# A two-layer decoder in one kernel: the first experts' gather, sums, norm, transpose and store, set into the first 18 slots of the third phase

## The chip, the cores and the metric

The kernel runs on one core of a Trainium2 chip. The metric is device time in microseconds (us), one launch from start to end. The engines have names of their own in the profile: PE is TensorE (matrix products and transposes), DVE is VectorE, ACT is ScalarE, POOL is GpSimd and SP is SyncE, which here only starts transfers. Every engine works through its own list of instructions in order; the lists are tied together by semaphores alone. So an instruction that waits also holds back everything behind it on its engine.

## The reference

Two decoder layers, each with three sublayers and a layer norm after every sum with the input (16 batches of 256 tokens with 256 features, float32):

```python
x = _layernorm(x + _L0_attn_ref(x, ...))
x = _layernorm(x + _L0_xattn_ref(x, ctx_1024, ctx_1024, ...))
x = _layernorm(x + _L0_ffn_ref(x, ...))
x = _layernorm(x + _L1_attn_ref(x, ...))
x = _layernorm(x + _L1_xattn_ref(x, ctx_1024, ctx_1024, ...))
x = _layernorm(x + _L1_ffn_ref(x, ...))
```

The six are a selective scan, a cross attention, 7 routed experts with a shared one, a causal attention with latent keys, a second, causal attention over the context, and 8 experts. The change touches the end of the third line (`_L0_ffn_ref`: the results of a token's two experts are added with their weights to the shared expert's result and the input, then normalised) and the start of the fourth.

## The kernel before, in words

The program is written as four phases, one after the other. At the end of each phase every engine waits for all that the phase still has under way, and only then goes on to the next.

**Second phase, the first experts.** Tokens are sorted by expert into 70 tiles of 128 (`TILES0`). A tile's results go from `y` by SP to the tensor `sorted_y` in device memory (L1472). When the last has landed, the end part begins, which I call the tail; it goes over the 16 batches `b`:

- POOL (L1429 to L1440): four indirect transfers (gathers) fetch the rows of `sorted_y` that belong to the batch's 256 tokens, two experts each, into `got`, 128x256 at a time. There are buffers for 4 batches, so the gathers of batch `b` wait for the sums of batch `b - 4`.
- DVE (L1314 to L1340): four weighted sums into `x_sum`, mean and variance, and then, in the same turn, the subtraction and scaling (the norm) of batch `b - 1`.
- ACT (L1399 to L1408): the reciprocal root as exp(-0.5 ln), which loads two function tables per batch, and the copy of the transposed batch from a PSUM bank to `x3T`.
- PE (L1213 to L1218): four 128x128 transposes of the normed batch.
- SP (L1473 to L1477): stores of the batch (`scratch_x3`) and of its transpose (`scratch_x3T`).

**Third phase, two attentions.** `slots()` (L1562) walks over 20 iterations of 16 slots (`NS`). In iteration `g` the first attention of batch `g` begins at slot 5; its later parts, and the second attention, follow in the iterations after. All five engine lists are written along these slots, and a slot `n` of iteration `g` holds for each engine what that engine does there. In iteration 0 the slots before 5 are empty, and the others hold only batch 0's part: query, key and value products (slots 5, 7, 8), scores with their largest (10 and 11), the context's values and keys (12 to 14), the second scores of heads 0 to 3 (15) and, in iteration 1, of heads 4 to 7 (slot 1); slot 2 there starts with the product of probabilities and values (`g_values`, L1637).

Ahead of the slots stand, in the kernel before, the parts that need no batch: SP starts the loads of the weights (L2119 to L2130: `kdown` and others, `fold_in` in two transfers of 1 MB, the context, the first two batches of `x3` and `x3T`); POOL fills constants and copies `kdown` (L2060 to L2070); PE and DVE multiply, head by head for 8 heads, two weight matrices into one (`fold`, L1691 to L1700 and L1890 to L1894), with two PSUM banks in turn. Batch 0's query product needs all 8 heads.

Of the kernel before, what the change touches and what calls it, by code (L numbers as in the profile page):

```python
# [7 lines left out]
FP32 = mybir.dt.float32  # L8
# [24 lines left out]
FH = HID1 // P  # L33
EPS = 1e-5
# [48 lines left out]
def program(nc, a, out, scratch_q, scratch_o, scratch_s, scratch_v, scratch_b, scratch_x2, scratch_x2T, scratch_x3,  # L83
            scratch_x3T, scratch_x5, sorted_x, sorted_y):
    ctx = ExitStack()
    with ctx:
# [118 lines left out]
        def first_phase():  # L205
# [641 lines left out]
            retire({name: 4 * BATCH for name in ("in_proj", "bc", "abs", "relu", "skip", "v_padded", "valued")})  # L847

# [4 lines left out]
        class Places:  # L853
# [4 lines left out]
            def __init__(self, sb, pre, n_experts, n_tiles, room, marks=None):  # L858
# [18 lines left out]
                self.y_index = new("y_index", [P, K], U32)  # L877
# [137 lines left out]
        def second_phase():  # L1015


            tiles = ExitStack()

            def sb(name, shape, dt=FP32):  # L1020
                return tiles.enter_context(nc.sbuf_tensor(name, shape, dt))

# [4 lines left out]
            E, N = E0 + 1, TILES0  # L1027
            w1_hi, w1_lo = split("w1_0", [P, E, FT, D])
            w2_hi, w2_lo = split("w2_0", [P, E, FT, D])
            w1_raw, w2_raw = sb("w1_0raw", [P, 4, FT, D]), sb("w2_0raw", [P, 4, FT, D])  # L1030
            tokens = sb("tokens0", [P, BATCH, FT, T])
            x_sum = sb("x_sum0", [P, BATCH, TT, D])
            biases = sb("biases0", [P, 2, E, D], F32R)
            biases_raw = x_sum[:, BATCH // 2:, :, :].rearrange("p b t d -> p (b t d)").rearrange("p (l e d) -> p l e d", l=2, e=E)
# [7 lines left out]
            x_tiles = sb("x0_tiles", [P, 4, D])  # L1042
# [7 lines left out]
            share = [sb(f"share0{i}", [P, ROWS]) for i in range(2)]  # L1050
            mean, rstd, stats = sb("mean0", [P, BATCH, TT, 2]), sb("rstd0", [P, BATCH, TT]), sb("stats0", [P, TT, 6])
            x3T = [x_tiles[:, 2 * i:2 * i + 2, :] for i in range(2)]
            places = Places(sb, "m", E0, N, x_sum[:, BATCH // 2:, :, :].rearrange("p b t d -> p (b t d)"))
# [37 lines left out]
            def tensor_program():  # L1091
# [121 lines left out]
                for b in range(BATCH):  # L1213
                    k = X[b % 2]
                    pe.wait_ge(S("normed0"), TT * b + TT)
                    pe.wait_ge(*k.free)
                    turn(k, x_sum[:, b, :, :]).then_inc(S("x3_turned"), 1)
                    k.free = S("x3T"), b + 1  # L1218

            def vector_program():  # L1220
# [90 lines left out]


                ln = S("ln_m")
                for b in range(BATCH + 1):  # L1314
                    if real(b):
                        dve.wait_ge(S("x2_added"), BATCH)
                        dve.wait_ge(S("share0"), 3)
                        dve.wait_ge(S(f"gotm{b % 4}"), 64 * (b // 4 + 1))
                        for k in range(2):
                            for tt in range(TT):  # L1320
                                at = TT * b + tt
                                if k:
                                    dve.wait_ge(ln, 10 * b + tt + 1)
                                v.scalar_tensor_tensor(x_sum[:, b, tt, :], got[(2 * at + k) % 16], share[k][:, at:at + 1], x_sum[:, b, tt, :],
                                                       ALU.mult, ALU.add).then_inc(ln, 1)
                        dve.wait_ge(ln, 10 * b + 4)
                        for tt in range(TT):
                            v.bn_stats(stats[:, tt, :], x_sum[:, b, tt, :]).then_inc(ln, 1)
                        dve.wait_ge(ln, 10 * b + 6)
                        for tt in range(TT):  # L1330
                            v.bn_aggr(mean[:, b, tt, :], stats[:, tt, :]).then_inc(ln, 1)
                    if real(b - 1):
                        dve.wait_ge(S("rstd_m"), b)
                        for tt in range(TT):
# [1256 lines left out]
```

## Time and profile before

| | us |
|---|---|
| three runs: lowest, median, highest | 3538.15, 3561.35, 3563.61 |
| the profiled execution's own time | 3541.97 |
| its span, first to last instruction | 3540.7 |
| end of the experts' last result store to the phase's end (the tail) | 2063.6 to 2157.5 |
| third phase's loads, constants and folding | 2157.5 to 2185.5 |
| iteration 0 of the slots, up to `g_values` of batch 0 | 2185.6 to 2213.6 |

Times inside the execution count from its first instruction. In the timeline a row is: start, duration, engine, line, operation, output<-inputs, count, and in brackets how long the engine had been idle and what ended it. In the grouped views a row gives the busy time and mean of all instructions of a line. Granted clock is TensorE's: 0.50 means its lower level of 1.2 GHz, 1.00 the full 2.4 GHz.

### The profile page before, as it was taken

To read this page: it belongs to the slowest core of one execution; us is meant where nothing else is said; L and a number is where in the kernel's file an instruction comes from. 1 tells how busy PE (TensorE), PEld (TensorE's weight loads), DVE (VectorE), ACT (ScalarE), POOL (GpSimd) and SP (SyncE) were. 2 spreads that over 40 slices of the span, in tenths; PEclk is the share of its full clock that TensorE was granted. 3 is DMA by queue.
4 is the path that set the end of the run, shared out by engine and by line. 5 is a ranking of instruction groups with operands and counts; after the bars stand their busy time and mean duration, and the time that the engine had idled before them with its cause. 6 is when DMAs were issued, how large, how long until landed. Compare 5 with 4: busy or idle time off the path is not lost.

```text
span 3540.7 us, 51112 instructions
## 1 busy us (share of the span) xinstructions
PE 2758.9 (78%) x17814; PEld 1896.2 (54%) x17814; DVE 2388.1 (67%) x3928; ACT 1809.6 (51%) x4193; POOL 1414.2 (40%) x929
## 2 busy tenths in 40 slices
PE   4788898888888888887669935788888888738980
PEld 3345455544445554444348933566666666627980
DVE  3999999989989998998556553445545455523336
ACT  3566666656666665664436452244453444423435
POOL 2565555556555555655103552112122122241006
PEclk8888898989889898898779965899999999869995
DMA  2033331233332223332224344334344443334224
GB/s 76 30 66 63 66 67 44 57 63 66 69 66 64 45 60 63 66 66 51 39 85 129 121 147 134 80 84 101 89 102 99 95 107 73 89 119 129 78 69 139
DMA packets 303743, 288.35 MB, mean 81 GB/s; under 512 B 78244, under 2 KB 274996, under 8 KB 300420
## 3 DMA queue, kind: packets, MB, share of 16 engines
q1 hardware_dynamic: 290534, 249.68, 29.2%
q0 software_dynamic: 12960, 35.41, 3.4%
q8 instruction: 149, 2.44, 0.3%
q14 instruction: 100, 0.82, 0.1%
HBM read 197.70 MB, written 87.29 MB: 80 GB/s over the span
## 4 chain that ended last, share of the span: by engine, by line
PE 48%; DVE 27%; issue 6%; ACT 5%; DMA 3%; POOL 3%; SPq 1%; DVEq 0%; POOLq 0%; ACTq 0%
DVE hs L487 9%; PE bank L337 6%; PE bank L175 3%; PE bank L183 3%; DVE nmaxC L508 3%; DVE hs L498 2%; DVE topX L1866 2%; PE bank L1785 2%; PE bank L2241 2%; PE bank L2243 2%; PE bank L2242 2%; PE bank L1679 1%; DVE probsC L513 1%; PE bank L1660 1%; PE bank L377 1%
## 5 line engine op out<-in xcount | busy, mean ns | idle before, releaser
L712 POOL TENSOR_TENSOR hs<-u,b_all 128x1024 f32<-128x1024 f32 x256 | 607.0, 2371 | 543.9 <-DVE hs L487 339.9
L487 DVE TENSOR_TENSOR_SCAN hs<-dA,hs 128x1024 f32<-128x1024 f32 x256 | 678.1, 2649 | 65.0 <-ACT dA L586 43.8
L337 PE MATMUL bank<-hs,ident 128*128 128x512 f32 x1024 | 577.3, 693 | 2.0 <-DVE hs L498 2.0
L586 ACT ACTIVATE dA<-delta,w_A_log 128x255 f32<-128x255 f32 x1024 | 433.7, 506 | 81.0 <-DVE hs L487 80.7
L595 ACT ACTIVATE bank<-bank,nmaxC 128x256 f32<-128x256 f32 x512 | 228.3, 446 | 333.8 <-DVE nmaxC L508 333.8
L498 DVE TENSOR_TENSOR hs<-hs,bank 128x1024 f32<-128x1024 f32 x256 | 312.5, 1221 | 25.5 <-DVE hs L487 0.5
L337 PEld LDWEIGHTS bank<-hs,ident 128*128 128x128 f32 x1024 | 203.2, 220 | 168.9 <-issue 155.1
L330 PE MATMUL bank<-bc,consts 96*128 96x256 bf16 x256 | 77.1, 302 | 165.6 <-DVE hs L498 165.0
L508 DVE TENSOR_REDUCE nmaxC<-bank 128x2 f32<-128x512 f32 x256 | 165.2, 685 | 52.2 <-PE bank L290 52.1
L513 DVE TENSOR_TENSOR probsC<-bank,keepT 128x512 f32<-128x512 f32 x256 | 164.2, 683 | 31.3 <-PE bank L298 31.0
L1866 DVE TENSOR_REDUCE topX<-bank 128x3 f32<-128x384 f32 x256 | 130.0, 551 | 72.5 <-PE bank L1650 72.3
L2450 POOL DMA_INDIRECT w_raw<-sorted_y,y_index x64 | 63.3, 989 | 258.9 <-DMA sorted_y<-y_tile 239.7
L289 PE MATMUL bank<-k_packed,q_packed 96*128 96x256 bf16 x512 | 133.6, 292 | 17.9 <-DMA k_packed<-scratch_q 10.0
L330 PEld LDWEIGHTS bank<-bc,consts 96*128 96x128 bf16 x256 | 25.4, 100 | 223.1 <-DVE hs L498 136.8
L154 POOL TENSOR_TENSOR rstdG<-rstdG,root 128x2 f32<-128x2 f32 x16 | 11.1, 695 | 331.0 <-DVE rstdG L148 331.0
L1982 ACT ACTIVATE probsX<-bank 128x384 f32<-128x384 f32 x256 | 114.3, 505 | 50.2 <-PE bank L1663 50.2
L1660 PE MATMUL bank<-q_packed,k_packed 96*128 96x256 bf16 (+1 forms) x512 | 121.6, 250 | 21.7 <-ACT probsG L1988 17.6
L365 PE MATMUL bank<-xT_in,w_in_w 128*128 128x256 f32 x512 | 124.9, 388 | 15.2 <-DMA w_out_w<-in_out_wT 12.8
L290 PE MATMUL bank<-hide,consts 128*128 128x256 bf16 x512 | 133.2, 291 | 0.0
L1911 DVE TENSOR_TENSOR attG<-attG,sumG 128x512 f32<-128x512 f32 x16 | 11.1, 692 | 177.4 <-ACT sumG L1993 177.4
L298 PEld LDWEIGHTS bank<-q_packed,k_packed 96*128 96x128 bf16 x512 | 53.0, 109 | 140.3 <-issue 70.4
L2362 DVE COPY y_tile<-bank 128x256 f32<-128x256 f32 x71 | 30.1, 424 | 142.9 <-PE bank L2243 142.9
(463 smaller groups left out, 7625.1 us busy)
## 6 DMA issues: line engine op xcount, KB each, us to landing
b_all<-scratch_b SPq DMA_DIRECT2D x64, 512.0 KB, 3.8
sorted_y<-y_tile SPq DMA_DIRECT2D x141, 128.0 KB, 1.7
scratch_q<-q_parts SPq DMA_DIRECT2D x96, 128.0 KB, 2.0
q_packed<-scratch_q SPq DMA_DIRECT2D x96, 128.0 KB, 4.7
scratch_q<-k_parts SPq DMA_DIRECT2D x96, 128.0 KB, 7.2
k_packed<-scratch_q SPq DMA_DIRECT2D x96, 128.0 KB, 5.2
x_tile<-sorted_x SPq DMA_DIRECT2D x71, 128.0 KB, 2.0
ctxT<-in_ctxT SPq DMA_DIRECT2D x32, 256.0 KB, 6.4
```

The costliest lines, as they stand in the source:

```text
L289: nc.tensor.matmul(dst, q_packed[b % 2][:, h, q * P:(q + 1) * P], k_packed[b % 2][:, h, :], start=True, stop=False)
L290: i = nc.tensor.matmul(dst, identb, hide[b % 2][:, q, :], start=False, stop=True)
L337: i = nc.tensor.matmul(Y[half].t[:, :], ident[:, :], flat(hs[(g - 1) % 3][:, 2 * half:2 * half + 2, :]), start=state == 0, stop=state == N ...
L487: nc.vector.tensor_tensor_scan(flat(h[:, :, :]), flat(dA[g % 2][:, :, :]), flat(h[:, :, :]), 0.0, ALU.mult, ALU.add).then_inc(S("scanned"), 1)
L498: nc.vector.tensor_tensor(h[:, :, :], h[:, :, :], CB[g % 2].t[:, 0:T].unsqueeze(1).broadcast_to([P, DT, T]), ALU.mult).then_inc(S("multipl ...
L508: nc.vector.tensor_reduce(nmax[:, :, j], halves(HB[j % 2].t[:, :]), AX.X, ALU.max, negate=True).then_inc(S("nmax"), 1)
L513: nc.vector.tensor_tensor(probs[(16 * a_ + j) % 7][:, :, :], halves(HB[j % 2].t[:, :]), keepT[a_ % 2][:, :, :], ALU.mult).then_inc(S("prob ...
L586: i = nc.scalar.activation(dA[(g + 1) % 2][:, d, 1:], delta[b % 2][:, d, 1:], ACT.Exp, scale=A[:, d, (g + 1) % NS:(g + 1) % NS + 1])
L595: i = nc.scalar.activation(k.t[:, q * T:(q + 1) * T], k.t[:, q * T:(q + 1) * T], ACT.Exp, bias=nmax[:, q, h:h + 1], accum_out=sums[:, q, h ...
L712: nc.gpsimd.tensor_tensor(hs[(g + 2) % 3][:, :, :], u[b % 2][:, :, :], b_all[:, (g + 2) % 8, :].unsqueeze(1).broadcast_to([P, DT, T]), ALU ...
L1660: nc.tensor.matmul(k.t[:, at:at + n], k_packed[b % 2][:, h, c * P:(c + 1) * P], q_packed[b % 2][:, h, q0:T], start=True, stop=False)
L1866: nc.vector.tensor_reduce(top[s][:, :, at], k.t[:, 0:T + P].rearrange("p (k n) -> p k n", k=3), AX.X, ALU.max, negate=True).then_inc(S("to ...
```

## The change

The tail is cut out of the second phase's five engine programs and put into five functions (`tensor_rest`, `vector_rest`, `scalar_rest`, `gpsimd_rest`, `sync_rest`), which `third_phase` receives. `step_of(n, g)` numbers the first 18 slots 0 to 17, and each engine calls its function at the head of such a slot, ahead of what the slot held before: POOL gathers batch `step`; DVE sums batch `step` and norms batch `step - 1`; ACT does the root of batch `step` and copies the transpose of batch `step - 2`; PE transposes, and SP stores, batch `step - 2`. Waits inside the functions are as before, save that the transposes use the last two PSUM banks and that the stores of batches 0 and 1 have semaphores of their own.

The phase's end now stands right behind the experts' last store, and the third phase's loads start there. The loads of `x3` and `x3T` for batches 0 and 1 move to slots 2 and 3, behind the wait for their stores; the constants on POOL to slot 3; the folding to slots 3 and 4, four heads each. At slot 1 of iteration 1 SP waits for the whole rest (`first_done`) before it stores a blank row and goes on, since the buffers `x_sum` and `got` now share memory (`joint`) with the second attention's packed keys and queries.

The five engine programs in the lower half of the diff are those of the third phase:

```diff
+            def step_of(n, g):
+                return NS * g + n if NS * g + n < BATCH + 2 else -1
...
-                for b in range(BATCH):
-                    k = X[b % 2]
+            def tensor_rest(step):
+                b = step - 2
+                if real(b):
+                    k = PS[6 + b % 2]
                     pe.wait_ge(S("normed0"), TT * b + TT)
                     pe.wait_ge(*k.free)
                     turn(k, x_sum[:, b, :, :]).then_inc(S("x3_turned"), 1)
...
+            def gpsimd_rest(b):
+                if b == 0:
+                    for i in range(3):
+                        pool.wait_ge(S(f"y0_store{i}"), 16 * len(range(i, N, 3)))
+                if real(b):
                     if b >= 4:
                         pool.wait_ge(S("ln_m"), 10 * (b - 4) + 4)
...
+            def sync_rest(step):
+                b = step - 2
+                if real(b):
+                    sp.wait_ge(S("normed0"), TT * b + TT)
+                    nc.sync.dma_start(rows_of(scratch_x3[b]), x_sum[:, b, :, :]).then_inc(S("x3_store" if b > 1 else f"x3_first{b}"), 16)
+                    sp.wait_ge(S("x3T"), b + 1)
...
             def tensor_program():
...
                 for n, g, t, m, x, e, w, u in slots():
+                    if step_of(n, g) >= 0:
+                        tensor_rest(step_of(n, g))
+                    if g == 0 and n in (3, 4):
+                        fold(range(4 * (n - 3), 4 * (n - 2)))
...
             def vector_program():
...
                 for n, g, t, m, x, e, w, u in slots():
+                    if step_of(n, g) >= 0:
+                        vector_rest(step_of(n, g))
+                    if g == 0 and n in (3, 4):
+                        fold(range(4 * (n - 3), 4 * (n - 2)))
+                    if g == 1 and n == 9:
+                        first_done(dve)
...
             def gpsimd_program():
...
                 for n, g, t, m, x, e, w, u in slots():
+                    if step_of(n, g) >= 0:
+                        gpsimd_rest(step_of(n, g))
+                    if g == 0 and n == 3:
+                        constants()
...
             def sync_program():
...
-                load_x3(0)
                 load_ctx(0)
                 for dst, src in x_loads:
                     nc.sync.dma_start(dst, src).then_inc(S("x1_dma"), 16)
-                load_x3(1)
                 load_ctx(1)
-                sp.wait_ge(S("zeroed"), 8)
-                nc.sync.dma_start(sorted_x[E1 * ROOM:E1 * ROOM + P], zeros[:, :]).then_inc(S("blank_row"), 16)
                 for n, g, t, m, x, e, w, u in slots():
+                    if step_of(n, g) >= 0:
+                        sync_rest(step_of(n, g))
+                    if g == 0 and n in (2, 3):
+                        sp.wait_ge(S(f"x3_first{n - 2}"), 32)
+                        load_x3(n - 2)
+                    if g == 1 and n == 1:
+                        first_done(sp)
+                        sp.wait_ge(S("zeroed"), 8)
+                        nc.sync.dma_start(sorted_x[E1 * ROOM:E1 * ROOM + P], zeros[:, :]).then_inc(S("blank_row"), 16)
```

POOL's list at the end of the tail, before. `w_0raw<-sorted_y` are the gathers, the memsets and the copies of `kdown` the constants, and the two rows on `k_proj` and `k_parts` batch 0's key in slots 15 and 0:

```order
L1439 DMA w_0raw<-sorted_y,y_indexm 128x256 x64
L2061 MEMSET shiftG 96x256
L2061 MEMSET shiftX 96x256
L2062 MEMSET ones 128x32
L2064 MEMSET Vb 128x1024 x3
L2065 MEMSET ones_r 128x128
L2066 MEMSET zeros 128x256
L2070 COPY kdown<-w_kdown 128x2x32 x8
L2057 TENSOR_TENSOR k_proj<-k_proj,k_parts 128x512
```

The same place on POOL with the change, where `joint` holds what `w_0raw` and `x_sum` held:

```order
L1458 DMA joint<-sorted_y,y_index 128x256 x16
L2117 MEMSET shiftG 96x256
L2117 MEMSET shiftX 96x256
L2118 MEMSET ones 128x32
L2120 MEMSET Vb 128x1024 x3
L2121 MEMSET ones_r 128x128
L2122 MEMSET zeros 128x256
L2126 COPY kdown<-w_kdown 128x2x32 x8
L1458 DMA joint<-sorted_y,y_index 128x256 x48
L2112 TENSOR_TENSOR k_proj<-k_proj,k_parts 128x512
```

The constants moved from behind the 64th gather to behind the 16th; nothing else lies between the gathers.

DVE's list at slots 10 and 11 of iteration 0, before, where `topG<-bank` takes the largest scores and `Wvo` is the last head's folding:

```order
L1893 COPY Wqk<-bank 128x2x32
L1894 COPY Wvo<-bank 32x256
L1866 TENSOR_REDUCE topG<-bank 128x3 x8
L1871 TENSOR_TENSOR topG<-topG 128x8
L1952 TENSOR_SCALAR VT<-bank,w_x1bvc 128x256 x2
```

The same slots on DVE with the change:

```order
L1912 TENSOR_REDUCE topG<-bank 128x3 x4
L1336 SCALAR_TENSOR_TENSOR joint<-joint,share 128x256 x4
L1340 BN_STATS stats<-joint 128x6 x2
L1343 BN_AGGR mean<-stats 128x2 x2
L1347 TENSOR_SCALAR joint<-joint,mean,rstd 128x256 x2
L1351 TENSOR_SCALAR rstd<-mean 128x2
L1352 ISA
L1912 TENSOR_REDUCE topG<-bank 128x3 x4
```

A whole batch of sums and norm now stands between the largest of heads 0 to 3 and those of heads 4 to 7, and so between every two slots.

PE's list at slots 3 to 7 with the change; `joint` with `ident` are the tail's transposes, `w_kup` and `w_vup` the folding, `Wqk` and `kdown` batch 0's query and key products (before, all 64 transposes came first, then all the folding, then these products):

```order
L1740 MATMUL bank<-w_kup,fold_in 128x32 x2
L1741 MATMUL bank<-fold_in,w_vup 32x256
L169 MATMUL bank<-ident,joint 128x128 x4
L1740 MATMUL bank<-w_kup,fold_in 128x32 x2
L1741 MATMUL bank<-fold_in,w_vup 32x256
...
L169 MATMUL bank<-ident,joint 128x128 x4
L176 MATMUL bank<-x3Tg,Wqk 128x256 x4
L169 MATMUL bank<-ident,joint 128x128 x8
L1790 MATMUL bank<-x3Tg,kdown 128x256 x4
```

On PE one batch's four transposes stand ahead of each slot's own products, so the products of a slot start after the norm of the batch two steps back.

## Rows read from the trace of the kernel before

**Rows 1.** The page's head: span and number of instructions.

```profile
span 3540.7 us, 51112 instructions
```

**Rows 2.** Windows: busy us of each engine (instructions) in two stretches, clock, DMA.

```profile
core 0: us, PE busy (x) PEld busy (x) DVE busy (x) ACT busy (x) POOL busy (x), PEclk, DMA share, GB/s
2064.00:2157.00 93.00, 17.84 (x64) 11.44 (x64) 55.31 (x176) 54.17 (x79) 62.54 (x64) 0.50 0.60 181
2157.00:2214.00 57.00, 39.60 (x210) 24.96 (x214) 15.78 (x35) 4.54 (x10) 7.46 (x18) 0.65 0.31 98
```

**Rows 3.** Waits, 2062 to 2157: who waited for whom, us in total, times, longest.

```profile
DVE x_sum L1324 <- DMA w_0raw<-sorted_y,y_indexm: 33.4, 16, 8.6
POOL w_0raw L1439 <- issue: 16.8, 55, 0.3
```

**Rows 4.** Timeline: first and last of 64 gathers, then batch 15 to its store.

```profile
2063.85 0.95 POOL L1439 DMA_INDIRECT w_0raw<-sorted_y,y_indexm  x1 [19.00 <-DMA sorted_y<-y_tile]
...
2144.80 0.95 POOL L1439 DMA_INDIRECT w_0raw<-sorted_y,y_indexm  x1 [0.30 <-issue]
2147.54 1.67 DVE L1324 SCALAR_TENSOR_TENSOR x_sum<-w_0raw,share,x_sum 128x256 f32<-128x256 f32 x4 [1.61 <-DMA w_0raw<-sorted_y,y_indexm]
2150.82 0.16 DVE L1339 TENSOR_SCALAR rstd<-mean 128x2 f32<-128x2 f32 x1
2152.53 0.20 ACT L1404 ACTIVATE rstd<-rstd 128x2 f32<-128x2 f32 x1
2152.64 0.58 ACT L1408 ACTIVATE x_tiles<-bank 128x512 f32<-128x512 f32 x1
2152.77 0.73 DVE L1335 TENSOR_SCALAR x_sum<-x_sum,mean,rstd 128x256 f32<-128x256 f32 x2 [1.79 <-ACT rstd L1404]
2153.56 1.11 PE L168 MATMUL bank<-ident,x_sum 128*128 128x128 f32 x4 [1.49 <-DVE x_sum L1335]
2155.33 0.36 SPq L1477 DMA_DIRECT2D scratch_x3T<-x_tiles  x1
```

**Rows 5.** Chain that ended last, in order of time: load, first and last folding.

```profile
2160.43 8.17 DMA fold_in<-in_wo
2168.59 0.24 issue
2168.84 1.03 PE bank L1698 x4
...
2183.77 1.01 PE bank L1699 x2
```

**Rows 6.** Timeline, 2213: end of the second scores, first product with the values.

```profile
2207.91 1.64 ACT L1988 ACTIVATE probsG<-bank 128x384 f32<-128x384 f32 x4 [15.53 <-PE bank L1620]
2209.70 1.00 PE L1617 MATMUL bank<-qG,K 32*128 32x256 f32 x8 [1.82 <-ACT probsG L1988]
2213.61 0.86 PE L1637 MATMUL bank<-probsG,VL 128*32 128x256 f32 x16
```

**Rows 7.** Timeline, 2157 to 2163: POOL's constants, and DVE beside them.

```profile
2157.57 3.34 DVE L1859 TENSOR_SCALAR next_row<-iota 128x8 f32<-128x8 f32 x1 [4.07 <-DMA scratch_x3T<-x_tiles]
2157.58 0.31 POOL L2061 MEMSET shiftG<- 96x256 bf16 x1 [11.84 <-DMA scratch_x3T<-x_tiles]
2161.27 1.47 POOL L2070 COPY kdown<-w_kdown 128x64 f32<-128x64 f32 x8
```

**Rows 8.** One tile's instructions: the gathers' duration, then issue to landing.

```profile
L1439 POOL DMA_INDIRECT w_0raw<-sorted_y,y_indexm x64: 945/949/1207, 2063.9 to 2144.8; - x64
DMA to landing us min/median/max: 2.7/3.0/3.9
```

**Rows 9.** Groups by line, 2157 to 2214: DVE's part of the folding.

```profile
L1894 DVE COPY Wvo<-bank 32x256 f32<-32x256 f32 x8 | 3.3, 418 | 0.1
L1893 DVE COPY Wqk<-bank 128x64 f32<-128x64 f32 x8 | 1.8, 225 | 19.5 <-PE bank L1699 19.5
```

**Rows 10.** Windows with granted clock, after the stretch that the change touches.

```profile
2210.00:2250.00 40.00, 30.75 (x238) 20.92 (x232) 12.65 (x31) 10.61 (x21) 7.64 (x6) 0.83 0.30 68
```

More of the change, by code:

```diff
@@ L33 @@
 FH = HID1 // P
+JOINT = 3 * BATCH * T
 EPS = 1e-5
@@ L1015, in second_phase, with last @@
         def second_phase():
-            tiles = ExitStack()
+            tiles, lasting = ExitStack(), ExitStack()
             def sb(name, shape, dt=FP32):
                 return tiles.enter_context(nc.sbuf_tensor(name, shape, dt))
+            def last(name, shape, dt=FP32):
+                return lasting.enter_context(nc.sbuf_tensor(name, shape, dt))
             def split(name, shape):
@@ L1049, in second_phase @@
             picked, apart0 = sb("picked0", [P, ROWS, 2]), sb("apart0", [P, ROWS])
[L1050 to L1053, printed above, removed]
+            places = Places(sb, "m", E0, N, joint[:, JOINT // 3:2 * JOINT // 3], y_index)
             got = [raw[:, e, k, :] for raw in (w1_raw, w2_raw) for e in range(4) for k in range(FT)]
@@ L1690, in turn_top, with fold @@
                     k.free = S("shift_" + low), 4 * b + 2
[L1692 to L1700 removed]
+                def fold(heads):
+                    for h in heads:
+                        k, r = G[h % 2], 32 * (h % 4)
+                        pe.wait_ge(S("fold_dma"), 32)
+                        pe.wait_ge(S("g_dma"), 80)
+                        pe.wait_ge(*k.free)
+                        for c in range(FT):
+                            nc.tensor.matmul(k.t[:, c * LAT:(c + 1) * LAT], fold_in[:, h, c * P:(c + 1) * P], kup[:, :], start=True, stop=True)
+                        nc.tensor.matmul(k.t[r:r + LAT, D:2 * D], vup[:, :], fold_in[:, h, D:2 * D], start=True, stop=True).then_inc(S("folding"), 1)
+                        k.free = S("folded"), h + 1
                 for n, g, t, m, x, e, w, u in slots():
+                    if step_of(n, g) >= 0:
+                        tensor_rest(step_of(n, g))
+                    if g == 0 and n in (3, 4):
+                        fold(range(4 * (n - 3), 4 * (n - 2)))
                     if n == 15 and real(g):
@@ L2184, in third_phase @@
                     e.wait_ge(S(f"x5_sorted{i}"), 32 * BATCH)
+            retire({name: BATCH for name in ("x3_turned", "x3T", "rstd_m", "var_ln0")})
+            retire({"x3_store": 16 * (BATCH - 2), "x3T_store0": 8 * BATCH - 16, "x3T_store1": 8 * BATCH - 16, "x3_first0": 32, "x3_first1": 32,
+                    "ln_m": 10 * BATCH, "share0": 3, "normed0": TT * BATCH})
+            retire({f"y0_store{j}": 16 * len(range(j, TILES0, 3)) for j in range(3)})
             once = ("q_g k_g v_g qG K4 VL o_g recip_g ln_of_recip_g x4_turned x4T q_x k_x v_x attX attG o_x recip_x ln_of_recip_x "
@@ L2498, in program @@
         first_phase()
-        second_phase()
-        third_phase()
+        rest = second_phase()
+        third_phase(*rest)
         fourth_phase()
```

202 lines of the change are left out of this document (108 added, 94 removed).

## The prediction

> **What bounds the kernel now.** I read the profile from the coarse view to the fine one. The page gives the span [rows 1]. Windows cut it where the change works: 2064 to 2157, the tail, and 2157 to 2214, the third phase's start up to batch 0's `g_values` [rows 2]. In the tail no engine is full: POOL is busy 62.5 of 93 us, DVE 55.3, ACT 54.2, and PE 17.8 at the lower clock (0.50). In the start all but PE stand nearly still. The tail's master shows in the waits [rows 3]: DVE's sums wait for gathered rows 16 times, once per batch, 33.4 us in all, while POOL's gathers mostly wait for nothing the profile shows ("issue", about 0.3 us at a time). So POOL's list of 64 gathers sets the pace. The timeline dates it: first gather 2063.85, last 2144.80 to 2145.75 [rows 4], that is 81.90 us or 1.28 us each, 5.12 per batch. Behind the last gather a chain runs out over DVE, ACT, PE and SP. Only then, at 2157.5, does the third phase start its loads; the chain that ended last goes through one of them, `fold_in` (8.17 us), and through eight foldings on PE from 2168.84 to 2184.78, 2.0 us a head [rows 5]. Iteration 0 follows, and the first product with the values starts at 2213.61 [rows 6]. Hence the stretch from first gather to `g_values` of batch 0 takes 2213.61 - 2063.85 = **149.76 us**, two parts in series that use different engines. Everything behind that point stays as it was.
>
> **The change, part by part.** I lay out the new stretch from the first gather, which can start no later than before: it waits for the same last store.
>
> *Gathers.* All 64 stay on POOL, in order: 81.90 us.
>
> *Constants on POOL.* They now lie between gathers 16 and 17. Before they ran from 2157.58 to 2161.27 + 1.47 = 2162.74 [rows 7]: 5.16 us, which move into the list that sets the pace. The last gather thus ends at 87.06. The key parts that POOL owes batch 0 come behind the last gather and delay none.
>
> *End of the chain.* From rows 4: last gather's end to batch 15's sums 1.79 us; sums' start to the end of its norm (2153.50) 5.96; transposes until 2154.67, 1.17. In slot 1 of iteration 1 PE then does the second scores of heads 4 to 7, whose banks come free by four exponentials. ACT gets to these once it has done batch 15's root and one copy: 5.19 + 0.58 + 1.64 [rows 4, 6], about 7.5 us behind the sums' start, where PE's transposes end at 7.13; I charge 0.4 us. The scores and the way to `g_values` take 2213.61 - 2209.70 = 3.91 [rows 6]. Sum: 81.90 + 5.16 + 1.79 + 5.96 + 1.17 + 0.4 + 3.91 = **100.3 us**, against 149.76: 49.5 us less.
>
> *What lies beside the gathers, at nothing, and its cover.* DVE needs 3.44 us per batch (2147.54 to 2150.98 [rows 4]), so it has 1.68 us to spare in each 5.12. Its foldings are 5.1 us of work, stretched by waits for PE [rows 9]; the rest of iteration 0 costs it 15.78 - 3.34 - 5.1 = 7.3 us [rows 2, 7, 9]. In slots 3 and 4: batch 3's sums start at 22.3 (16 gathers, 1.8 landing) and DVE is free at 25.7. PE has two heads ready by then and needs 4 us for two more, so DVE ends its four near 31. Batch 4 lands only near 32.6, because of the constants; then the other four heads end near 41.7, and batch 5, there since 37.7, is 4 us late. The next gather that needs those sums is batch 9's, near 51: the four buffers hide the delay, and DVE, gaining 1.68 a batch, is back on pace at batch 8. The 7.3 us lie in slots 10 to 14, where the spare time is 5 x 1.68 = 8.4. PE has 17.8 + 39.6 = 57.4 us of work in 87 and ACT 54.2 + 4.5 = 58.7 [rows 2]: both fit.
>
> *Loads.* The weights start about 93 us earlier, against the first gathers, whose landing took 2.7 to 3.9 us alone [rows 8]. A landing may be later by as much as 17 us without price: POOL waits for batch 0's sums only at its 17th gather, 25.6 us in, and on the old pace they start at 4 x 1.28 + 1.79 = 6.9.
>
> *Added waits.* SP waits in slots 2 and 3 for the stores of batches 0 and 1 (issue to landing of such a store is about 2 us: 2155.33 to 2157.5 [rows 4, 7]); behind it queue the two reloads of `x3`, which PE needs at slot 5 (15 us later), and the next stores, which buffers hide: 0. PE waits at each slot's head for the norm two batches back; behind it stand that slot's products, for which ACT and DVE wait, but DVE has a whole batch of sums to do meanwhile, longer than most of the products (3.44 against 2 to 4 us): 0. In slot 1 of iteration 1 SP waits for all stores; behind it queue the blank row and batch 0's key packing, which DVE wants in slot 9. ACT copies batch 15's transpose only behind the exponentials and key parts, so the packing may start some 3 us later against `g_values` than before; bounds 0 and 3, I take 0, because slot 9 is 16 us off.
>
> *Clock.* PE idles between slots, so `g_values` starts at the lower clock, but the scores just ahead of it ran slowly before too. The next 40 us held 30.75 us of PE work at 0.83 [rows 10]. Bounds: 0, and 30.75 x (0.83 / 0.50 - 1) = 20 us if the clock stayed down throughout. I take **2 us**, near the low end, since PE has the same dense work from there on as it had before.
>
> Sum: 49.5 - 2 = **47.5 us** saved. The profiled execution took 3541.97 us, 1.3 more than its span; that makes 3494.5. The runs shown stand at 3538, 3561 and 3564, so their median lies 19 us above the profiled one, and a median of the changed kernel would lie anywhere from 3494 to 3514. I name the middle, 3503.
>
> **A rule against the change.** POOL writes a gather's descriptors while DVE works. In the tail each gather took 945 to 1207 ns with DVE busy 59% of the time [rows 2, 8]; yet DVE's tiny `next_row`, beside POOL's memsets, lasted 3.34 us [rows 7], so the two engines can hold each other up. The Trainium skill, "SBUF — State Buffer", section "SBUF: two separate sides", says that the two share a pair of ports as an exclusive lock, and that a DMA issued by GpSimd beside certain VectorE operations waits for its descriptors (about 3100 ns for one that takes 620 alone). By that figure, an estimate: if every gather beside the 12.4 us of added DVE work, some ten, were held for 2.5 us, the sum would lose 25 us. The added DVE operations mostly read PSUM, and those of the tail itself are already in the 1.28, so I leave the sum alone.
>
> **The rivals.**
>
> *Slots lengthen instead of hiding.* In-order lists could make DVE the bound: its own work plus the folding's wall is 16 x 3.44 + 15.9 + 7.3 = 78.2 us, only 8.9 under POOL's 87.06, and it starts 6.9 us later. If neither the folding (15.9) nor the later slots (7.3) were covered, 23.2 us would come on top: saved 24, giving 3518 against the profiled run, 3527 in the middle: within 1%. For it: the tight spare time in slots 10 to 14. Against it: four buffers.
>
> *Some gathers are held up by the added DVE work.* Ten gathers, each longer by the 3.2 us by which `next_row` exceeded the 0.16 of DVE's other tiny operation [rows 4, 7], cost 32 us: saved 15, 3526 (3536 in the middle), no measurable change. Against it: 1207 ns was the longest of 64.
>
> *Every gather gets dearer (slower).* If in the slots each of the 64 took longer, the gain is gone at 47.5 / 64 = 0.74 us more, 2.02 instead of 1.28 us; the kernel is slower by 1% from (47.5 + 35.5) / 64 = 1.30 us more, 2.58 us: some 3577. For it speaks only `next_row`; against it all 64 rows beside a DVE busy 59%.
>
> *The change does not do what it says.* Were the loads and folding still behind the last gather, the 47.5 us would shrink to nothing; but the lists show all three ahead of it, and none waits for the rest.
>
> **How the numbers follow.** 1% (35 us) is about what a measurement of this kernel can tell from no change, as its runs spread by 0.7%. Forecast as stated, 36 to 52 saved: 0.76, with its own range 3488 to 3526 over the profiled run and the median. Lengthened slots: 0.13, ending at 3537. Ten gathers held: 0.06. Dear gathers: 0.04. No effect: 0.01. Faster 0.77 (the forecast, and the mild end of lengthened slots with 0.01), same 0.19 (0.12 + 0.06 + 0.01), slower 0.04. The range 3484 to 3533 holds the forecast and half of the lengthened slots.
>
> **What would show it.** Right: gathers of 0.95 us with gaps of 0.3 throughout, one gap of some 5 us behind the 16th; `g_values` of batch 0 about 100 us behind the first gather; weights landed inside the first 25 us; folding beside the gathers. Wrong: gathers that wait for DVE's sums (DVE is the bound), gathers above 1.3 us (a port), a landing of more than 17 us at the start (transfers), or a clock that stays at 0.50 for the 40 us behind `g_values`.

## The result

With the change the kernel takes 3512.5 us, the median of 4 runs (3501.03 to 3516.51), against 3554.83 of the kernel before beside it (4 runs, 3538.15 to 3563.61). The ratio is 0.9869, with a 95% interval of 0.985 to 0.9889: faster by 1.3%. Forecast were 3503 us, 3484 to 3533, and "faster by over 1%" with a chance of 0.77. In a later comparison the same two kernels stood at 3511.65 and 3558.33, ratio 0.9889 (0.9841 to 0.9936): faster again, but the upper end of that interval is short of the 1%.

The profiled execution took 3501.03 us. Its page begins:

```profile
span 3499.7 us, 51137 instructions
```

The stretch that the prediction was about, from the first of the 64 gathers to batch 0's first product with the values, now looks as follows. A row of the timeline is start, duration, engine, line, operation, output<-inputs, count, and the idle time before it; `joint` holds what `w_0raw` and `x_sum` held:

```profile
2070.12 0.94 POOL L1458 DMA_INDIRECT joint<-sorted_y,y_index  x1 [18.75 <-DMA sorted_y<-y_tile]
...
2080.90 1.72 DVE L1336 SCALAR_TENSOR_TENSOR joint<-joint,share 128x256 f32<-128x256 f32 x4 [11.23 <-DMA joint<-sorted_y,y_index]
...
2090.00 0.33 POOL L2117 MEMSET shiftG<- 96x256 bf16 x1
...
2090.56 2.75 POOL L2120 MEMSET Vb<- 128x1024 f32 x3
...
2093.65 2.54 POOL L2126 COPY kdown<-w_kdown 128x64 f32<-128x64 f32 x8
...
2096.34 0.98 POOL L1458 DMA_INDIRECT joint<-sorted_y,y_index  x1 [0.16 <-issue]
...
2156.23 1.13 POOL L1458 DMA_INDIRECT joint<-sorted_y,y_index  x1 [0.30 <-issue]
...
2160.20 1.66 DVE L1336 SCALAR_TENSOR_TENSOR joint<-joint,share 128x256 f32<-128x256 f32 x4
...
2165.41 0.74 DVE L1347 TENSOR_SCALAR joint<-joint,mean,rstd 128x256 f32<-128x256 f32 x2 [1.79 <-ACT rstd L1418]
...
2166.21 1.07 PE L169 MATMUL bank<-ident,joint 128*128 128x128 f32 x4 [1.68 <-DVE joint L1347]
...
2167.53 1.24 PE L1658 MATMUL bank<-qG,K 32*128 32x256 f32 x8 [0.25 <-ACT probsG L2041]
...
2171.79 1.49 PE L1678 MATMUL bank<-probsG,VL 128*32 128x256 f32 x16
```

2171.79 - 2070.12 = **101.67 us**, where the kernel before needed 149.76 [rows 4, 6]: 48.1 us less. The gathers run from 2070.12 to 2157.36 with one gap of 6.35 us behind the 16th, in which POOL fills the constants. Windows of the two parts, the gathers and the way from the last one to `g_values`, show where the engines' work now lies (busy us and instructions of each engine, granted clock, DMA share, GB/s; compare [rows 2]):

```profile
core 0: us, PE busy (x) PEld busy (x) DVE busy (x) ACT busy (x) POOL busy (x), PEclk, DMA share, GB/s
2070.00:2157.00 87.00, 45.89 (x190) 29.67 (x190) 60.13 (x187) 49.07 (x72) 67.84 (x80) 0.62 0.73 224
2157.00:2172.00 15.00, 10.60 (x80) 6.87 (x84) 7.23 (x24) 10.16 (x19) 2.67 (x3) 0.61 0.58 186
```

PE does 45.89 us of work beside the gathers, where it did 17.84. Who waited for whom between 2069 and 2175 (us in total, times, longest), and all gathers as one tile (ns: shortest, median, longest; then issue to landing):

```profile
DVE joint L1336 <- DMA joint<-sorted_y,y_index: 19.5, 7, 11.2
POOL joint L1458 <- issue: 16.9, 56, 0.3
POOL joint L1458 <- DVE joint L1336: 0.9, 3, 0.3
...
L1458 POOL DMA_INDIRECT joint<-sorted_y,y_index x64: 942/946/1212, 2070.1 to 2156.2; - x64
...
DMA to landing us min/median/max: 2.7/3.5/6.9
```

DVE waits for rows 7 times instead of 16 [rows 3]. The gathers booked as waiting for DVE waited 0.30 us each, as long as any gap between two of them: no gather waits for DVE.

The 40.9 us between the two profiled executions split up along landmarks of the timeline: first gather 6.3 us later (2070.12 against 2063.85), the stretch 48.1 shorter, from there to batch 15's product with the values 1.9 shorter (806.5 against 808.4), and the rest 2.8 longer (521.4 against 518.6): 6.3 - 48.1 - 1.9 + 2.8 = -40.9. The 2.8 lies in the second experts' phase, whose code was not changed, and a second pair of profiles (below) has it again (520.8 against 518.1). Four of the variants below, rest ahead, five gathers, three gathers and folding ahead, do not have it (517.8 to 518.7). Its cause is open.

### The profile page after: what moved, and what is told of

Read it like the earlier page. It is cut to its first block, busy times and chain, and to the rows that moved or that the text cites. A ratio compares the mean times of both kernels' runs of the same rounds, so it can differ in the third digit from the quotient of the medians.

```text
span 3499.7 us, 51137 instructions
## 1 busy us (share of the span) xinstructions
PE 2759.4 (79%) x17814; PEld 1898.2 (54%) x17814; DVE 2385.5 (68%) x3928; ACT 1807.6 (52%) x4193; POOL 1413.2 (40%) x929
## 3 DMA queue, kind: packets, MB, share of 16 engines
q8 instruction: 149, 2.44, 0.3%
## 4 chain that ended last, share of the span: by engine, by line
PE 48%; DVE 28%; issue 6%; ACT 5%; DMA 3%; POOL 3%; SPq 1%; DVEq 0%; POOLq 0%; ACTq 0%
DVE hs L488 9%; PE bank L338 6%; PE bank L184 3%; PE bank L176 3%; DVE nmaxC L509 3%; DVE hs L499 2%; DVE topX L1912 2%; PE bank L2313 2%; PE bank L1831 2%; PE bank L2315 2%; PE bank L2314 2%; DVE probsC L514 1%; PE bank L1720 1%; PE bank L1701 1%; PE bank L1678 1%
## 5 line engine op out<-in xcount | busy, mean ns | idle before, releaser
L587 ACT ACTIVATE dA<-delta,w_A_log 128x255 f32<-128x255 f32 x1024 | 433.7, 505 | 82.3 <-DVE hs L488 81.9
L1912 DVE TENSOR_REDUCE topX<-bank 128x3 f32<-128x384 f32 x256 | 130.0, 551 | 70.1 <-PE bank L1691 69.9
L1701 PE MATMUL bank<-joint 96*128 96x256 bf16 (+1 forms) x512 | 121.7, 250 | 21.7 <-ACT probsG L2041 17.5
```

The source lines that it names most:

```text
L587: i = nc.scalar.activation(dA[(g + 1) % 2][:, d, 1:], delta[b % 2][:, d, 1:], ACT.Exp, scale=A[:, d, (g + 1) % NS:(g + 1) % NS + 1])
L1701: nc.tensor.matmul(k.t[:, at:at + n], k_packed[b % 2][:, h, c * P:(c + 1) * P], q_packed[b % 2][:, h, q0:T], start=True, stop=False)
L1912: nc.vector.tensor_reduce(top[s][:, :, at], k.t[:, 0:T + P].rearrange("p (k n) -> p k n", k=3), AX.X, ALU.max, negate=True).then_inc(S("to ...
```

## The experiments

Each run's times along these landmarks, from its own profile, in us ("last" is the end of the 64th gather; of more or fewer, the last). Changes of the stretch are counted from 101.6, the mean of the changed kernel's two profiles:

| kernel | first gather at | last, from first | stretch to `g_values` | `g_values` of batch 0 to 15 | own time |
|---|---|---|---|---|---|
| before | 2063.9 | 81.9 | 149.8 | 808.4 | 3542.0 |
| before, second profile | 2055.3 | 81.8 | 149.9 | 822.8 | 3547.4 |
| with the change | 2070.1 | 87.2 | 101.7 | 806.5 | 3501.0 |
| the same, second profile | 2066.0 | 87.2 | 101.5 | 820.8 | 3510.5 |
| rest ahead of the slots | 2053.6 | 87.7 | 124.6 | 821.1 | 3518.6 |
| five gathers a batch | 2057.1 | 107.6 | 121.0 | 820.3 | 3518.3 |
| three gathers a batch | 2059.0 | 69.9 | 93.0 | 822.9 | 3494.4 |
| folding ahead of the slots | 2067.9 | 92.8 | 107.0 | 825.4 | 3520.3 |
| folding spread over four slots | 2059.3 | 86.5 | 101.0 | 824.7 | 3507.6 |
| loads twice | 2067.3 | 86.9 | 101.0 | 820.9 | 3512.0 |
| constants on DVE | 2065.2 | 81.9 | 96.6 | 820.7 | 3504.6 |
| constants on DVE, folding spread | 2066.6 | 82.3 | 96.6 | 808.8 | 3494.8 |

**How far an execution repeats itself.** Both kernels were profiled once more, unaltered.

> The changed kernel, unaltered. Theory: the change acts in one stretch only, so the stretch from the first gather to batch 0's first product with the values (101.67 us in the first profile) comes back within 0.5 us, and so does the way from there through the third phase; the first gather itself, which came 6.3 us later than in the profile of before, may move by some us either way, since no code ahead of it was changed. Rival: the 6.3 us belong to the change (other addresses of buffers in the phases ahead), then the first gather stands at 2070 again, within 1 us. Ratio to before: 0.985 to 0.989 by either.

> The kernel before, unaltered, for a second profile. In the third phase the pitch from one iteration to the next is 54.67 us throughout in the first profiles of before and after, but 56.2 to 56.3 in half or more of the iterations of most other runs, with a granted clock of 0.94 against 0.97 and the same busy times of DVE and ACT. Theory: that is scatter from execution to execution and belongs to neither kernel; this profile then shows pitches of 56.2 us as well, in several iterations, and with them a time some 10 to 17 us over the first profile's 3541.97; the stretch from first gather to first product with the values stays at 149.75 within 1 us. Rival (the longer pitch belongs to the changed kernels): 54.67 throughout, and a time that differs for other reasons.

The stretch came back within 0.2 us in both. The code around it did not, against what was expected of the changed kernel: the first gather stood at 2066.0 and 2055.3, and the third phase from batch 0 to 15 took 14 us more in both. The second profile of before was only 5.5 us longer as a whole, not 10 to 17, since its first gather came 8.6 us earlier. The chain that ended last shows the longer third phase in the second profile of before, where one row per iteration is the context's product with its weights:

```profile
2508.36 3.95 PE bank L1785 x8
...
2564.55 3.92 PE bank L1785 x8
...
2619.25 3.92 PE bank L1785 x8
```

The pitch is 56.19 us and then 54.70. Two such iterations in the second profile of the changed kernel, as windows, differ in the granted clock and PE's busy time, while DVE and ACT worked equally long:

```profile
2488.30:2544.50 56.20, 48.24 (x498) 36.03 (x494) 28.82 (x81) 24.45 (x48) 11.27 (x11) 0.94 0.43 95
2544.50:2599.20 54.70, 46.69 (x498) 35.16 (x494) 28.85 (x81) 24.45 (x48) 11.28 (x11) 0.97 0.44 96
```

The first profiles of both kernels had 54.7 us throughout from batch 3 on. If the runs near the median have the longer pitch, which no trace shows, that makes 14 of the 19 us by which the profiled execution of before lay under its median. What decides the pitch of an iteration stays open; it belongs to neither kernel, and a kernel's own time carries some 15 us of it. The stretch is the sharper measure, and the other verdicts rest on it. That the first gather came 6.3 us later in the first pair is scatter of the same sort: with the instructions ahead unchanged, though not the places of their buffers, it lies between 2053.6 and 2070.1 over the twelve profiles. Whether a shift of a few us of the mean hides in that, they cannot tell.

**Only the loads and the folding beside the gathers.** On every engine all 18 steps run ahead of the slots; on PE:

```diff
+                for step in range(BATCH + 2):
+                    tensor_rest(step)
+                    if step in (3, 4):
+                        fold(range(4 * (step - 3), 4 * (step - 2)))
                 for n, g, t, m, x, e, w, u in slots():
-                    if step_of(n, g) >= 0:
-                        tensor_rest(step_of(n, g))
-                    if g == 0 and n in (3, 4):
-                        fold(range(4 * (n - 3), 4 * (n - 2)))
```

> All 18 steps of the rest run ahead of the slots on every engine; the loads still start at the beginning, and the folding, the constants and the reloads of x3 keep their places between the same steps. So only iteration 0 of the slots is put back behind the gathers. Theory (the gathers set the pace and hide all that stands beside them): iteration 0 took 28.0 us on its own before (2185.6 to 2213.6); it would start when PE has turned batch 15, about 97.5 us behind the first gather, so batch 0's first product with the values comes at about 125 us instead of 101.7: 23 to 25 us slower than the changed kernel, ratio to before about 0.994. What stays saved, about 25 us, is then the loads and the folding. Rival (slots lengthen, most of iteration 0 was never hidden): 0 to 10 us slower than the changed kernel, ratio 0.987 to 0.990.

Measured: a stretch of 124.6 us, 23.0 more than with the change, and a ratio to before of 0.9935 (0.9913 to 0.9956). In its timeline batch 0's query product stands directly behind the last transposes:

```profile
2150.01 1.11 PE L169 MATMUL bank<-ident,joint 128*128 128x128 f32 x4 [1.49 <-DVE joint L1347]
2150.91 3.62 PE L176 MATMUL bank<-x3Tg,Wqk 128*128 128x256 f32 x8
...
2178.19 1.51 PE L1678 MATMUL bank<-probsG,VL 128*32 128x256 f32 x16
```

From there to the product with the values it takes 27.3 us, about what iteration 0 took before (28.0). So the 48.1 us split into 25.1 for the loads, the constants and the folding, and 23.0 for iteration 0; the second half is not lost in longer slots.

**One gather more or fewer per batch.** The sums wait for five, or for three, gathers of their batch instead of four.

```diff
+                    nc.gpsimd.indirect_dma_start(SPARE[b % 4][:, :], None, sorted_y[0:N * P],
+                                                 bass.IndirectOffsetOnAxis(y_index[:, at:at + 1], 0)).then_inc(S(f"gotm{b % 4}"), 16)
```

> A fifth gather per batch repeats the fourth one's rows into a spare tile that nothing reads; the sums wait for it too. Theory (POOL's list sets the stretch): 16 more gathers at 1.28 us, so the stretch from first gather to the first product with the values grows by 20.5 us, from 101.7 to about 122. Rival (DVE's list sets it): POOL has room, and the stretch grows by 0 to 8 us. If the gathers shared something that makes each dearer (the DMA engines, full at that time), more than 22 us.

```diff
                             at = 2 * (TT * b + tt) + k
+                            if k and tt:
+                                continue
```

> One of a batch's four gathers is left out (second expert of the second half of the tokens; the sum then takes what the buffer holds), so the results differ from the reference; all else is as in the changed kernel. It measures how far the next bound lies behind POOL's list. POOL's list shrinks by 16 x 1.28 = 20.5 us. Theory: DVE is next. In the changed kernel's profile DVE works from 2080.90 to 2163.63, 82.7 us, of which some 8 us are idle for gathered rows; so the stretch shrinks by 6 to 9 us only, to about 94, and DVE's sums no longer wait for rows behind the folding. Rival 1 (POOL's list alone matters, DVE far from full): the whole 20.5 us, to about 81. Rival 2 (DVE already sets the pace): 0 to 2 us.

Measured: with five the last gather ends 20.4 us later and the stretch grows by 19.4 to 121.0. POOL's list sets it, nearly one to one; the missing 1 us lies behind the last gather: batch 15's sums started 1.78 us behind it instead of 2.84 (below). With three the list shrinks by 17.3 us, the stretch by 8.6 only. There DVE has become the bound, as the waits and the timeline of that kernel say:

```profile
DVE joint L1336 <- DMA joint<-sorted_y,y_index: 10.4, 2, 9.7
...
2102.05 0.95 POOL L1460 DMA_INDIRECT joint<-sorted_y,y_index  x1 [3.20 <-DVE joint L1336]
```

Behind the first batch DVE waits for rows only once more (0.7 us), and now a gather waits 3.20 us for DVE's sums. But the 8.6 us are not all a distance between two lists: 1.8 of them are the clock. The last scores, ahead of `g_values`, took 2.44 us there, all at the full clock, and 4.26 at the lower one with the change. Their windows (three gathers, then the change):

```profile
2149.50:2152.00 2.50, 2.48 (x36) 1.74 (x39) 0.00 (x0) 1.72 (x4) 1.28 (x2) 1.00 0.91 282
2167.50:2171.80 4.30, 4.27 (x33) 2.73 (x33) 0.00 (x0) 2.01 (x4) 2.31 (x2) 0.50 0.90 288
```

Batch 15's sums, the end of DVE's list, start 83.2 us behind the first gather there and 90.0 with the change, 6.8 apart; and the first sums start at 9.3 instead of 10.2 to 10.8, with one gather less to wait for. So DVE's list lies some 6 us under POOL's in the changed kernel: the rival "slots lengthen" was that near.

**Where the folding stands.** Once all of it ahead of the slots, once two heads a slot in slots 1 to 4 (the same two edits on PE and DVE):

```diff
-                    if g == 0 and n in (3, 4):
-                        fold(range(4 * (n - 3), 4 * (n - 2)))
+                    if g == 0 and 1 <= n <= 4:
+                        fold(range(2 * (n - 1), 2 * n))
```

> All eight foldings ahead of the slots on PE and DVE. fold_in lands some 12 us behind the first gather, the folding takes 2.0 us a head, so DVE starts batch 0's sums about 28.4 us behind the first gather instead of 10.8, some 18 us late. Theory: the four buffers and the constants hide all but the last of it: the 17th gather, due at 26.4 us, waits for batch 0's sums until about 30.1, so the stretch grows by 3 to 5 us, to about 105.5, and DVE catches up behind it. Rival 1 (no cover): 16 to 18 us more. Rival 2 (all covered): 0.

> The folding lies two heads a slot in slots 1 to 4 instead of four a slot in slots 3 and 4. Theory: nothing to gain, since no gather waits for DVE: the stretch stays at 101.6 within 0.5 us, though batch 5's sums, 4 us behind their rows before, now come within 1 us of them. If fold_in lands too late for slot 1 (it was issued 2 us behind the first gather and took 6 to 10 us), DVE waits there and loses a few us at no price. Rival (DVE's list sets the pace): 2 to 4 us less.

Folding ahead makes DVE 18.7 us late, and the cover shows its edge. Timeline of that kernel, DVE's last folding, its first sums, and POOL's 17th gather:

```profile
2091.23 1.46 POOL L2124 COPY kdown<-w_kdown 128x64 f32<-128x64 f32 x8
...
2096.90 0.43 DVE L1940 COPY Wvo<-bank 32x256 f32<-32x256 f32 x1
2097.36 1.67 DVE L1336 SCALAR_TENSOR_TENSOR joint<-joint,share 128x256 f32<-128x256 f32 x4
2099.31 0.98 POOL L1458 DMA_INDIRECT joint<-sorted_y,y_index  x1 [6.62 <-DVE joint L1336]
```

The 17th gather comes 31.4 us behind the first instead of 26.2, and the stretch grows by 5.4: of 18.7 us the four buffers hide all but these. That is 0.4 over the upper end of what was expected, since the folding ended 1.1 us later than reckoned. Folding spread changes the stretch by -0.6, though batch 5's sums now start 1.5 us behind their rows instead of 4.8. The 0.6 is the 0.8 us by which the constants were quicker in that run, not the folding: behind the 16th gather lie 5.54 us there instead of 6.34. Folding in two lumps costs nothing.

**More to load.** Another 2 MB stand ahead of `fold_in` on SP's queue:

```diff
+                nc.sync.dma_start(fold_more[:, :, 0:D], a["wqT"].rearrange("(h p) n -> p h n", p=GHD)).then_inc(S("fold_dma"), 16)
+                nc.sync.dma_start(fold_more[:, :, D:2 * D], a["wo"].rearrange("(h p) n -> p h n", p=GHD)).then_inc(S("fold_dma"), 16)
```

> The two 1 MB halves of fold_in are loaded a second time, into a tile that nothing reads, ahead of the first ones; the folding waits for all four. So 2 MB more stand against the first gathers. At the 350 GB/s that the changed kernel's profile shows there, that is some 6 us, by which the first rows land later: DVE's first sums 16 to 17 us behind the first gather instead of 10.8. Theory (a late landing has no price as long as the 17th gather finds batch 0 summed): the stretch stays at 101.6 within 1 us, no gather waits for more than the 0.30, and only DVE's waits differ. Rival (the loads and the gathers pay for each other): the gathers themselves, or the folding, come late and the stretch grows by 3 to 6 us.

The price is nothing (101.0, in a run whose constants were quicker by 0.9 us), but not for the reason given: the first sums did not come later at all, 10.6 us behind the first gather. The loads paid. `fold_in` landed 14.4 and 16.7 us behind its issue instead of 6.1 and 10.1, and SP itself was held, as its rows show:

```profile
2070.16 1.73 SPq L2184 DMA_DIRECT2D fold_in<-in_wqT  x1
2071.93 3.87 SPq L2185 DMA_DIRECT2D fold_in<-in_wo  x1
2075.84 4.65 SPq L2164 DMA_DIRECT2D ctxT<-in_ctxT  x1
...
2077.92 1.67 DVE L1336 SCALAR_TENSOR_TENSOR joint<-joint,share 128x256 f32<-128x256 f32 x4 [11.03 <-DMA joint<-sorted_y,y_index]
```

With the change alone these three issues took 0.47, 0.59 and 1.85 us; here they take 10 us. In this run the longer queue of loads thus did not push back the gathers. The Trainium skill, "DMA: Bandwidth & Descriptors", section "Queues, rings and completion order", says that each DMA engine takes turns between the queues that have work for it, a packet at a time; the unmoved first sums agree. How the share comes about inside an engine, no run here shows.

**Constants off POOL.** If POOL's list sets the stretch and DVE has some 6 us to spare, the constants belong on DVE, in the 11 us in which it waits for the first rows:

```diff
-                    if g == 0 and n == 3:
-                        constants()
...
+                for s in "GX":
+                    nc.vector.memset(shift[s][:, :], 0.0).then_inc(S("zeroed"), 1)
...
+                for i in range(GKV):
+                    for r in range(4):
+                        nc.vector.tensor_copy(kdown4[:, :, i, r, :], kdown[:, :, i * LAT:(i + 1) * LAT]).then_inc(S("kdown4"), 1)
```

> The constants and the copies of kdown move from POOL's list, where they lie between the 16th and the 17th gather, to DVE's, ahead of its first sums, where DVE waits 11.2 us for the first rows anyway. Theory: the gap of 6.35 us between the gathers becomes 0.30, the last gather ends at 81.2 us instead of 87.2, and since DVE's own bound lay 8.7 us below (with three gathers, 92.99 against 101.6), the stretch shrinks by 5 to 6 us, to about 96. If the folding in two lumps then makes gathers wait for DVE, 1 to 3 us of it are lost again. Rival: copies on POOL and DVE are slow beside each other whichever engine holds them (1.47 us became 2.54), so DVE needs as long as POOL did, its first sums come late by 1 to 3 us, and the gain stays near 6 us all the same, or the gathers' 0.95 us grows.

> Both at once: constants on DVE ahead of its first sums, the folding two heads a slot in slots 1 to 4. Theory: the last gather ends at 81.2 us, no gather waits for DVE, the stretch takes 95 to 96 us, 6 us less than with the change alone; ratio to before about 0.985 to 0.986, which is inside the interval of the changed kernel's 0.987 to 0.989, so only the stretch can tell. Rival (DVE is the next bound as soon as POOL's list is shorter): 98 us or more, with gathers that wait for sums.

Both take 96.6 us, 5.0 less than the change alone, just over what was expected (about 96, and 95 to 96). Timeline of the kernel with both, DVE:

```profile
2070.00 0.86 DVE L1953 COPY kdown<-w_kdown 128x64 f32<-128x64 f32 x8
2076.88 1.67 DVE L1336 SCALAR_TENSOR_TENSOR joint<-joint,share 128x256 f32<-128x256 f32 x4 [6.01 <-DMA joint<-sorted_y,y_index]
```

The constants vanish in DVE's wait, of which 6.01 us are left. Of the 6.05 us taken from POOL's list 1 was not won: in these runs the gathers themselves took 82 us, as in the kernel before, against 81.2 without the constants in the changed one. Spreading the folding adds nothing here either. As time the version is not distinguishable from the change: ratio 0.9877 (0.9856 to 0.9898) over 5 runs, median 3505.38 against 3555.21 before.

## Why the prediction was right, and where its terms were off

**The bound.** That POOL's gathers set the stretch is shown by five gathers (19.4 of 20.5 us), and that DVE's list is next by three. The prediction sized that list well: 78.2 us, against 77.4 from the first sums to the end of batch 15's statistics with three gathers (0.7 of it a wait for rows). Its 8.9 us below POOL's 87.06 is another thing than the 8.6 by which the stretch shrank: it counts neither the clock nor DVE's later start, which the prediction only names, and that the two numbers agree is luck.

**Gathers and constants: 87.06 forecast, 87.24 measured**, out of two errors that cancel. The constants took 6.05 us instead of 5.16, since the copies of `kdown` needed 2.54 us instead of 1.47 [rows 7]; the gathers alone 81.2 instead of 81.90.

**End of the chain: 13.2 forecast, 14.4 measured.** The mis-sized term is the first one: batch 15's sums started 2.84 us behind the last gather, not 1.79. The chain that ended last leaves POOL's list at batch 13, whose last rows landed 4.93 us after their gather started, where [rows 8] had 3.9 at most:

```profile
2145.85 4.93 DMA joint<-sorted_y,y_index
2150.80 1.70 DVE joint L1336 x4
...
2156.05 1.68 DVE joint L1336 x4
...
2159.42 0.86 DVE k_proj L2017 x2
2160.28 1.59 DVE joint L1336 x4
```

From there DVE worked without a pause, through batch 14's sums and a bias of batch 0's keys, to batch 15's. The prediction gave slots 10 to 14 a spare time of 8.4 us for 7.3 of work and charged nothing; that held as far as batch 13, where DVE had to wait 1.39 us for its rows, but left nothing to make up a late landing with. Nor is DVE's other work needed for such a delay. With the rest ahead of the slots DVE had none, and stood waiting for batch 15's rows, which landed 2.7 us behind the last gather's end (2141.25):

```profile
2143.99 1.67 DVE L1336 SCALAR_TENSOR_TENSOR joint<-joint,share 128x256 f32<-128x256 f32 x4 [2.23 <-DMA joint<-sorted_y,y_index]
```

The 1.79 taken from before was the landing of its last rows. What failed in the term is that it took landings to stay as they had been: their median is 3.5 us instead of 3.0 [rows 8]. Why they took longer even at the end of the gathers stays open.

Sums to norm took 5.95 (5.96 forecast), the wait for the banks 1.38 (1.57), the scores 4.26 (3.91). Together with the 87.24 that makes 101.7 against 100.3.

**What lies beside the gathers at nothing.** The folding's delay was nearly as reckoned: batch 5's sums at 2114.19, 4.8 us behind their rows (forecast: 4), and DVE waiting for rows again only at batch 9 (forecast: back on pace at 8). The added waits of SP and PE appear nowhere between the last gather and `g_values`; the terms add up without them. The landing came later than anywhere before (6.9 us at most, [rows 8] had 3.9), so that the first sums stood 10.8 us behind the first gather, and no gather waited: right. The limit, first sums at most 6.9 + 17 = 23.9 us behind the first gather, is borne out by the folding put ahead: there they started at 29.5, 5.6 over it, and the stretch grew by 5.4.

**The clock: the step that failed.** Charged were 2 us behind `g_values`, between 0 and 20. It did start at the lower clock, as forecast: its first 16 products took 1.49 us, against 0.86 [rows 6]. But nothing was lost over the way that follows. Windows of 40 us behind `g_values`, and up to about the second next batch's, first after, then before; ahead of those of before, its last scores:

```profile
2171.79:2211.79 40.00, 29.05 (x239) 19.82 (x238) 13.22 (x32) 12.77 (x24) 7.62 (x6) 0.88 0.45 99
2171.79:2268.30 96.51, 72.56 (x595) 50.79 (x598) 38.61 (x88) 29.89 (x58) 14.24 (x12) 0.84 0.41 88
```

```profile
2209.70:2213.60 3.90, 3.90 (x32) 2.47 (x32) 0.00 (x0) 1.00 (x2) 2.31 (x2) 0.56 0.02 4
2213.60:2253.60 40.00, 28.99 (x232) 20.00 (x230) 12.65 (x31) 12.25 (x24) 6.49 (x5) 0.87 0.39 87
2213.60:2312.00 98.40, 74.49 (x596) 52.67 (x598) 38.81 (x88) 29.69 (x58) 14.28 (x12) 0.81 0.38 84
```

The granted clock over these two iterations was 0.84 instead of 0.81, and from product to product they took 96.7 us instead of 98.6; the second profiles say the same (96.8 and 98.6). The gain is small and not sturdy: with the folding spread or ahead the same way took 100.7 and 101.3. Where the clock did cost something, 0.35 us, the prediction charged nothing: in the last scores, which ran at 0.50 instead of 0.56. The key packing's 3 us, charged at nothing, cannot be seen in it.

**The time.** Against the profiled execution 47.5 us were forecast and 40.9 measured, but the stretch gave 48.1. Of the rest, the first gather's 6.3 us moves from profile to profile, while the 1.9 less and 2.8 more behind the stretch came back in the second pair. The named 3503 was the middle of 3494 to 3514, since one profile and three runs of before did not say where its profile stood. It stood at the low end, and the measured median of 3512.5 lies near the upper end of that span, as reckoned from the median of before.

**The rivals.** Gathers held up by DVE's added work, and gathers dearer throughout, both fall: 942/946/1212 ns against 945/949/1207 [rows 8], with DVE busy 69% of the time. The rule weighed against the change stopped no gather.

## What to carry over

When two stretches in series are each bound by a different engine's list, lay the second beside the first, and reckon the new stretch as the longest list with its own run-out, not as a sum of busy times: here it came out within 1.4 us. Then look for what still stands in that list and could be done elsewhere (the constants), and ask of the second longest list how near it is; leaving out a quarter of the first one's work measures that, if the clock of the part behind it is compared too. And where untouched phases vary by 15 us from run to run, judge a gain of 5 by landmarks of the stretch itself, not by the kernel's time.

## What the runs showed of the hardware

POOL's constants and DVE's work can lengthen each other, but not in every pairing. DVE's sums, with two inputs from SBUF, ran beside POOL's memsets at 1.67 us and cost them nothing (2.75 us for the three large ones), yet beside the copies of `kdown` these took 2.54 us instead of 1.47 [rows 7]. DVE's norm ran into the memsets and took twice its time (first row):

```profile
2092.60 1.58 DVE L1347 TENSOR_SCALAR joint<-joint,mean,rstd 128x256 f32<-128x256 f32 x2
...
2096.90 0.84 DVE L1347 TENSOR_SCALAR joint<-joint,mean,rstd 128x256 f32<-128x256 f32 x2
```

With nothing of POOL's beside it the pair takes 0.70 to 0.74 us, and beside gathers 0.70 to 0.87, as in the second row. In the kernel with the folding ahead, where DVE only copied from PSUM, the copies of `kdown` took 1.46 us; and `next_row`, 3.34 us beside the memsets [rows 7], now takes 0.17 with none beside it. The Trainium skill, "SBUF — State Buffer", section "SBUF: two separate sides", has this as an exclusive lock that DVE needs for its fast modes, and, for two inputs from SBUF, only against a GpSimd operation that reads SBUF. The rows agree as to which pairings meet: copies read SBUF, memsets do not. They differ in how long one holds up the other: the section speaks of one instruction, but `next_row` came to its end only when the sixth memset had run (2160.91 against 2160.88). The lock itself no run here shows. The gathers, for which the section warns of a long block, did not show it: beside DVE operations of under 0.6 us each the longest took 1212 ns.
